# Routing tokens to experts batch by batch instead of all four batches at once

**Trace summary.** One profiled execution on the slowest core, in us unless ns is written; L12 is line 12 of the kernel. 1 busy time (PEld: TensorE's weight loads), 2 busy tenths in 40 slices (PEclk: granted clock), 3 DMA queues, 4 the chain that ended last, 5 costly groups with the idle time before them and its releaser, 6 DMA issues. The chain is left out here.

```text
span 2330.0 us, 49563 instructions
## 1 busy us (share of the span) xinstructions
PE 1777.5 (76%) x19286; PEld 1376.8 (59%) x19287; DVE 1274.7 (55%) x2702; ACT 883.9 (38%) x1819; POOL 406.1 (17%) x404
## 2 busy tenths in 40 slices
PE   8999956656788857999984099984884669962895
PEld 8999922312576634344444099973564569962794
DVE  6565559589455466777735022224886665543232
ACT  6555535254000033677762033324441224411341
POOL 0000005326000020000001612221000445503121
PEclk9999968879799978899995599997787555575898
DMA  5110000000000015112106211114110230024112
GB/s 173 35 31 19 1 13 0 0 1 0 1 0 0 0 33 130 26 44 49 38 4 249 68 45 51 51 40 107 17 29 6 68 69 0 2 70 189 43 50 91
DMA packets 115081, 107.30 MB, mean 46 GB/s; under 512 B 53091, under 2 KB 104352, under 8 KB 114338
## 3 DMA queue, kind: packets, MB, share of 16 engines
q1 hardware_dynamic: 107970, 92.18, 14.4%
q0 software_dynamic: 6720, 13.80, 1.8%
q10 hardware_dynamic: 288, 0.00, 0.0%
HBM read 78.78 MB, written 34.67 MB: 49 GB/s over the span
## 5 line engine op out<-in xcount | busy, mean ns | idle before, releaser
L374 PE MATMUL img_out<-img_w,img_feat 128*128 128x192 f32 x1728 | 284.8, 329 | 12.5 <-ACT img_feat L352 9.2
L374 PEld LDWEIGHTS img_out<-img_w,img_feat 128*128 128x128 f32 x1728 | 284.3, 192 | 12.4 <-ACT img_feat L352 8.8
L1271 DVE TENSOR_REDUCE att_peak<-att_bank 128x1 f32<-128x512 f32 x240 | 153.2, 683 | 40.1 <-PE att_bank L1378 38.7
L1325 ACT ACTIVATE att_probs<-att_bank 128x512 f32<-128x512 f32 x240 | 132.1, 611 | 71.2 <-PE att_bank L1390 71.0
L297 DVE SCALAR_TENSOR_TENSOR img_rest<-img_x,img_back,img_whole 128x1024 f32<-128x1024 f32 x60 | 77.0, 1283 | 119.9 <-ACT img_whole L339 119.9
L448 POOL TENSOR_TENSOR txt_read<-txt_state,txt_c_row 128x1536 f32<-128x1536 f32 x32 | 110.0, 3437 | 167.5 <-DVE txt_state L516 167.5
L1378 PE MATMUL att_bank<-values_k,values_q 96*128 96x512 bf16 x480 | 122.9, 321 | 9.4 <-DVEq L1264 6.4
L615 PE MATMUL txt_bank<-txt_read,all_ident 128*128 128x512 f32 x192 | 103.5, 681 | 32.5 <-POOL txt_read L448 32.4
L1390 PE MATMUL att_bank<-values_q,values_k 99*128 99x512 bf16 x480 | 114.3, 304 | 1.9 <-ACT att_probs L1325 1.0
L516 DVE TENSOR_TENSOR_SCAN txt_state<-txt_decay,txt_bank 128x1536 f32<-128x1536 f32 x32 | 107.3, 3352 | 1.1
L1876 PE MATMUL moe_slots_bank<-moe_w,moe_slots_hT 128*128 x576 | 101.8, 327 | 0.7 <-DVE moe_slots_y L1812 0.7
(11 more groups left out here) (431 smaller groups left out, 4015.2 us busy)
## 6 DMA issues: line engine op xcount, KB each, us to landing
moe_w<-in_moe_w SPq DMA_DIRECT2D x16, 576.0 KB
ffn_w<-in_ffn_w SPq DMA_DIRECT2D x16, 576.0 KB
qk_rows<-qk_parts SPq DMA_DIRECT2D x8, 720.0 KB, 6.2
values_q<-qk_rows SPq DMA_DIRECT2D x72, 80.0 KB, 2.8
values_k<-qk_rows SPq DMA_DIRECT2D x72, 80.0 KB, 3.1
img_x<-in_x SPq DMA_DIRECT2D x20, 256.0 KB, 2.9
moe_x_rows<-in_moe_blank SPq DMA_DIRECT2D x1, 4632.0 KB, 17.0
moe_slots_x<-moe_x_rows SPq DMA_DIRECT2D x48, 96.5 KB, 1.9
```

Of the source, the lines that this page charges most:

```text
L374: ins = nc.tensor.matmul(out[:, t, 0:C], feat[:, g % RING, part, t * P:(t + 1) * P], w[:, k, :], start=(k == 0), stop=(k == KTILES - 1))
L1271: ring.take(nc.vector.tensor_reduce(peak[:, j, s, 0:1], bank[:, slot, :], AX.X, ALU.max))
L1325: ring.take(nc.scalar.activation(probs[:, m % KEEP, j, 0:UNIT], bank[:, slot, :], ACT.Exp, scale=float(D) ** -0.5))
```

**Old kernel.**

| | us |
|---|---|
| time, median of 3 runs | 2328.84 |
| range of the runs | 2322.32 to 2333.43 |
| the profiled execution's own time | 2331.74 |
| its span in the trace | 2330.0 |
| TensorE busy in it | 1777.5 |
| VectorE busy | 1274.7 |
| ScalarE busy | 883.9 |
| GpSimd busy | 406.1 |

**Reference program.**

```python
logits = xf @ Wrouter
topk_w, topk_idx = jax.lax.top_k(logits, K)
topk_w = jax.nn.softmax(topk_w.astype(jnp.float32), axis=-1).astype(x.dtype)
we = jnp.zeros((N, E), x.dtype).at[jnp.arange(N)[:, None], topk_idx].add(topk_w)
...
h = jax.nn.gelu(xf @ W1e, approximate=False)
return (acc + we_e[:, None] * (h @ W2e), None)
```

**Patch.** Both routings go batch by batch. Normalized rows are written straight into the buffer that is scattered; for k = 2 this buffer has a second copy of each row, made by ScalarE, with its own home column. Choices, counts and places are computed for one batch at a time, and expert slots are given out as the counts come: an expert keeps its partly filled slot from batch to batch, and takes new ones from the next free slots. So an expert's slots need not be consecutive any more, and the table of experts by slot is worked out from the ends of 32 pieces (4 batches times 8 experts) instead of 8. GpSimd scatters a batch's rows when their places are known. The loops over the batches are unrolled. The core of the diff:

```diff
-        xn = m.sbuf("xn", [P, TILES, C + 1])
+        xn = m.sbuf("xn", [P, k, TILES, C + 1])
...
                 fill(nc, pool, set_up, ((ones[:, :], 1.0), (z.xT[CH:CH + 1, :, :], 1.0)))
-                pool.sem_inc(kept, 1)
-                with pool.Fori(0, B) as b:
-                    pool.wait_ge(z.xn_ready, b * TB + TB)
-                    pool.sem_inc(pool_own, 1)
-                    nc.gpsimd.tensor_copy(xn[:, bass.ds(b * TB, TB), 0:C], z.xn[:, :, :]).then_inc(copied, 1)
-                    pool.wait_ge(copied, b + 1)
-                    pool.wait_ge(z.psum_ready, b + 1)
-                    pool.sem_inc(kept, 1)
+                pool.wait_ge(home_ready, k)
                 pool.wait_ge(blank_in, 16)
-                pool.wait_ge(where_ready, 1)
-                for j in range(k):
-                    pool.wait_ge(home_ready, j + 1)
-                    pool.sem_inc(pool_own, 1)
-                    for t in range(TILES):
-                        nc.gpsimd.indirect_dma_start(out=x_rows, out_offset=bass.IndirectOffsetOnAxis(ap=where[:, j, t:t + 1], axis=0),
-                                                     in_=xn[:, t, :], in_offset=None).then_inc(scattered, 16)
-                    pool.wait_ge(scattered, 16 * (j + 1) * TILES)
+                for b in range(B):
+                    pool.wait_ge(where_ready, b + 1)
+                    for j in range(k):
+                        if j == 1:
+                            pool.wait_ge(copied, b + 1)
+                        for t in range(b * TB, (b + 1) * TB):
+                            nc.gpsimd.indirect_dma_start(out=x_rows, out_offset=bass.IndirectOffsetOnAxis(ap=where[:, j, t:t + 1], axis=0),
+                                                         in_=xn[:, j, t, :], in_offset=None).then_inc(scattered, 16)
+                pool.wait_ge(scattered, 16 * k * TILES)
...
+                def normalize(b):
+                    norm_rows(nc, dve, own, z, lambda s: src[:, b * TB + s, :], b, lambda s: xn[:, 0, b * TB + s, 0:C])
+
+                def choose(b):
+                    dve.wait_ge(logits_psum, b + 1)
+                    mine = logits[:, of(b), :]
+                    step.step(nc.vector.tensor_copy(mine, bank[:, LOGITS + b % 2, 0:TB * NARROW].rearrange("p (s e) -> p s e", s=TB)[:, :, 0:E]))
+                    step.count(nc.vector.tensor_tensor(above[:, :, :, :], other(mine), this(mine), ALU.is_gt))
+                    step.step(nc.vector.tensor_tensor(ties[:, :, :, :], other(mine), this(mine), ALU.is_equal))
+                    step.step(nc.vector.tensor_tensor(ties[:, :, :, :], ties[:, :, :, :],
+                                                      before[:, :, :].unsqueeze(1).to_broadcast([P, TB, E, E]), ALU.mult))
+                    step.step(nc.vector.tensor_tensor(above[:, :, :, :], above[:, :, :, :], ties[:, :, :, :], ALU.add))
+                    step.step(nc.vector.tensor_reduce(rank[:, :, :], above[:, :, :, :], AX.X, ALU.add))
+                    for j in range(k):
+                        step.count(nc.vector.tensor_scalar(chosen[:, j, of(b), :], rank[:, :, :], float(j), None, ALU.is_equal))
+                    step.wait()
+                    if k == 2:
+                        nc.vector.tensor_tensor(either[:, :, :], chosen[:, 0, of(b), :], chosen[:, 1, of(b), :], ALU.add).then_inc(chosen_ready, 1)
+                    else:
+                        nc.vector.tensor_copy(either[:, :, :], chosen[:, 0, of(b), :]).then_inc(chosen_ready, 1)
+
+                def place(b):
+                    dve.wait_ge(counted, b + 1)
+                    step.step(nc.vector.tensor_copy(last_tile[:, b, :, 1:].rearrange("p e t -> p t e"),
+                                                    bank[:, TOTAL, 0:TB * E].rearrange("p (t e) -> p t e", t=TB)))
+                    step.step(nc.vector.tensor_tensor_scan(ahead[:, b].rearrange("p e t -> p (e t)"), keep[:, :, :].rearrange("p e t -> p (e t)"),
+                                                           last_tile[:, b].rearrange("p e t -> p (e t)"), 0.0, ALU.mult, ALU.add))
...
+                    step.step(nc.vector.tensor_tensor_scan(first_slot[:, b, :], keep_slots[:, :], added[:, b, :], 0.0, ALU.mult, ALU.add))
...
+                    nc.vector.tensor_copy(where[:, :, of(b)], row_f[:, :, :]).then_inc(where_ready, 1)
...
+                def experts_by_slot():
+
+                    ends = first_slot[0:1, :, 1:].unsqueeze(1).to_broadcast([1, slots, B, E])
+                    step.count(nc.vector.memset(expert_f[:, :], 0.0))
+                    step.step(nc.vector.tensor_tensor(passed[:, :, :].rearrange("o s (b e) -> o s b e", b=B), ends,
+                                                      slot_no[:, :].unsqueeze(2).unsqueeze(3).to_broadcast([1, slots, B, E]), ALU.is_le))
+                    step.step(nc.vector.tensor_reduce(expert_f[:, 2:], passed[:, :, :], AX.X, ALU.add))
...
+                for j in range(k):
+                    nc.vector.tensor_scalar(xn[:, j, :, C], home[:, :], float(j * B * N), None, ALU.add).then_inc(home_ready, 1)
+                choose(0)
+                for b in range(B):
+                    if b + 2 < B:
+                        normalize(b + 2)
+                    place(b)
+                    if b + 1 < B:
+                        choose(b + 1)
                 if k == 2:
-
-                    dve.wait_ge(scattered, 16 * TILES)
-                    nc.vector.tensor_scalar(xn[:, :, C], home[:, :], float(B * N), None, ALU.add).then_inc(home_ready, 1)
+                    shares()
+                experts_by_slot()
...
+                def columns(b):
+                    act.wait_ge(z.psum_ready, b + 1)
+                    if b >= 1:
+                        act.wait_ge(logits_psum, b)
+                    copy_transposed(nc, bank, z.xT, z.xT_ready, *((ln[:, 0, :], ln[:, 1, :]) if k == 2 else ()))
+                    if k == 2:
+                        act.wait_ge(z.xn_ready, TB * (b + 1))
+                        nc.scalar.activation(xn[:, 1, of(b), 0:C], xn[:, 0, of(b), 0:C], ACT.Copy).then_inc(copied, 1)
+
+                root(nc, act, z, 0)
+                root(nc, act, z, 1)
+                act.wait_ge(loaded, LOADED)
+                columns(0)
+                columns(1)
+                for b in range(2, B):
                     root(nc, act, z, b)
-                    act.wait_ge(loaded, LOADED)
-                    act.wait_ge(z.psum_ready, b + 1)
-                    copy_transposed(nc, bank, z.xT, z.xT_ready, *((ln[:, 0, :], ln[:, 1, :]) if k == 2 else ()))
+                    columns(b)
...
+                def products(b):
+                    pe.wait_ge(z.xn_ready, TB * (b + 1))
+                    if b >= 1:
+                        pe.wait_ge(z.xT_ready, COPIES * b)
+                    transpose_rows(nc, pe, lambda s, c: xn[:, 0, b * TB + s, c * CH:(c + 1) * CH], ident, bank, z.psum_ready)
+                    pe.wait_ge(z.xT_ready, COPIES * (b + 1))
+                    if b == 0:
+                        pe.wait_ge(loaded, LOADED)
                     for s in range(TB):
                         for c in range(2):
-                            out = bank[:, bass.ds(b + LOGITS, 1), s * NARROW:(s + 1) * NARROW].rearrange("p o e -> p (o e)")
-                            ins = nc.tensor.matmul(out, z.xT[rows_of(c, k == 1), c, s * P:(s + 1) * P],
+                            ins = nc.tensor.matmul(bank[:, LOGITS + b % 2, s * NARROW:(s + 1) * NARROW], z.xT[rows_of(c, k == 1), c, s * P:(s + 1) * P],
                                                    wr[rows_of(c, k == 1), c, :], start=(c == 0), stop=(c == 1))
                     ins.then_inc(logits_psum, 1)
 
-                pe.wait_ge(chosen_ready, 1)
-                mask = either[:, :, :].rearrange("p t e -> p (t e)")
-                nc.tensor.matmul(bank[:, EARLIER, 0:TILES * E], earlier[:, :], mask, start=True, stop=True)
-                nc.tensor.matmul(bank[:, TOTAL, 0:TILES * E], ones[:, :], mask, start=True, stop=True).then_inc(counted, 1)
+                def counts(b):
+                    pe.wait_ge(chosen_ready, b + 1)
+                    mask = either[:, :, :].rearrange("p t e -> p (t e)")
+                    nc.tensor.matmul(bank[:, EARLIER, 0:TB * E], earlier[:, :], mask, start=True, stop=True)
+                    nc.tensor.matmul(bank[:, TOTAL, 0:TB * E], ones[:, :], mask, start=True, stop=True).then_inc(counted, 1)
+
+                pe.wait_ge(set_up, 2)
+                products(0)
+                products(1)
+                for b in range(B):
+                    counts(b)
+                    if b + 2 < B:
+                        products(b + 2)
```

More of the change, by code:

```diff
@@ L1504, in route_tokens @@
     slots = slots_for(k)
+    PIECES = B * E
     with Memory(nc, f"{name}_route") as m:
@@ L1515, in route_tokens @@
         logits = m.sbuf("logits", [P, TILES, E])
-        above = m.sbuf("above", [P, TILES, E, E])
-        ties = m.sbuf("ties", [P, TILES, E, E])
```

(129 more changed lines are left out.)

**Predicted.** GpSimd's scatters were taken to bound the first routing and VectorE the second once scatters start after the first batch. Savings of 26 to 27 and about 8.5 us, together 35, gave 2294 us, between 2282 and 2309.

**Effect.** The kernel now needs 1.6% less time.

| | before | after |
|---|---|---|
| time, median of 4 runs each, us | 2325.85 | 2291.28 |
| range of the runs, us | 2322.32 to 2333.43 | 2289.35 to 2292.51 |
| span of the profiled execution, us | 2330.0 | 2288.8 |

The ratio is 0.9844, with a 95% interval of 0.982 to 0.9868: the kernel became 1.6% faster, by 34.6 us.

A forecast was written before the change was run, and what follows sets the result against it.

The forecast's parts named there:

- the tail of a routing is GpSimd's scatters: Both routings: GpSimd hands out rows last, 40 scatters then 20, 1.28 us apart; the slots start only after the last.
- starting them after the first batch moves their end by as much as the start moves: First routing: first rows at about 1252, GpSimd stays the limit, scatters end at 1303 instead of 1330.
- The first routing's saving: First routing: scatters beginning after the first batch end 26 to 27 us sooner.
- first rows at about 1252: First routing: from 1235.9, the first batch's choice (3.5), counts, one normalization (4.3) and placing steps (4.5) precede the first rows.
- 51 us of scatters: First routing: GpSimd needs ten times 1.28 us, so 12.8 a batch, and ends at 1252 + 51 = 1303.
- The second routing's saving: Second routing: last rows placed near 2142, scatters done near 2148.5 instead of 2157, about 8.5 us saved.
- VectorE as the limit: Second routing: five scatters take 6.4 us, less than VectorE's batch, so VectorE sets the pace.
- VectorE's time for a batch: Both routings: VectorE's work on one batch, put at about 12.5 us.
- nothing else moves: Outside the routings: number of slots and their work stay the same; extra copy and longer expert table are hidden.
- The way to a longer time: Routings: scatters need 2.1 us instead of 1.28 beside weights' load and busy VectorE; kernel 2345 us; chance of slower 0.03.
- the 33 of the first routing: First routing: scatters of 2.1 us each instead of 1.28 would take 33 us back.

**Why the prediction was right, with two sizes off and one loss left out.**

**That the tail of a routing is GpSimd's scatters, and that starting them after the first batch moves their end by as much as the start moves.** Right, and it is the main cause of the gain. The two routings took 85.7 and 66.0 us instead of 115.8 and 79.3, 43.4 us together. With the scatters held back until all batches were placed, and everything else of the change left in, they took 116.1 and 84.5 us and the kernel 2342.22 us, 0.5% more than the kernel before in the same rounds (interval 0.3% to 0.7%), while the kernel after took 1.6% less. That run kept the loss in the scan that is told below, 10 us, and its second routing was 5 us longer than before, partly by a lower clock: going batch by batch saves nothing by itself, and the whole gain is the overlap.

**The first routing's saving, said to be 26 to 27 us from first rows at about 1252.** Under-sized: 30.1. From the first normalization to the first scatter 29.7 us were said (1252 less 1222.27), and 27.8 were measured; then 51 us of scatters were said and 52.2 measured. The first scatter came 1.9 us sooner than said, and the scatters took 1.2 us longer; what was left out is the edge of the stage. Before, VectorE's first normalization began 1.72 us after the stage's first load was issued, as it waited for a signal from GpSimd behind its two fills; after, it began 0.04 us after it. And from the last scatter to the first load of the slots it took 5.7 us instead of 6.4.

**The second routing's saving, said to be 8.5 us with VectorE as the limit.** VectorE is the limit there, as said: GpSimd waited 4.69, 3.15 and 2.43 us between batches. But the saving was 13.3 us. The last rows were said to be placed 58.5 us after the first normalization, and that took 54.9; the earlier start gave another 1.7 us. VectorE's time for a batch had been put at 12.5 us; from one batch's places to the next it took 11.9, 9.3 and 8.5 us, as only the first of these spans still holds a normalization. These terms are the step that was mis-sized: 43.4 us were saved in the routings where 35 were said. The 13.3 us hang on the clock as well: the old second routing took 79.3 us at a granted clock of 0.63 up to its first scatter, and 82.2 us at 0.56 in a run of the kernel before that differed only by idle increments far ahead of it.

**That nothing else moves ("the number of slots and their work stay the same").** True of the slots, 234.4 and 234.5 us up to the combine, but not of the program. The scan of the delta attention, which the change doesn't touch, took 158.3 us instead of 148.2. The cause is where its loop stands in TensorE's program: the unrolled first routing puts about 200 more instructions ahead of it. With 57 idle semaphore increments, for which nothing waits, ahead of the loop, so that it stands 256 instructions from its old place, the scan of the kernel after took 147.8 us; with 199 ahead of it in the kernel before, it took 158.3 us there, and that kernel became 10.1 us slower. That 34.6 us were measured where 35 were forecast is therefore luck: an under-sized saving and an unforeseen loss of nearly the same size met, and 43.4 less 10.1 are 33.3. The other stages, of both signs, make up the 7.9 us by which the two traces differ beyond that. Their code is the same in both kernels, and they vary by some us from one execution to the next; for the projection the clock shows why, for the others that stays open.

**The way to a longer time: scatters of 2.1 us each beside the weights' load and a busy VectorE.** It came in a trace amount: no run shows 2.1 us but for a single scatter, and of the 51 us between 2294 and 2345 the forecast worked out only the 33 of the first routing. The starts of the 40 scatters are 1.31 us apart instead of 1.28, the slowest took 1.65 us while VectorE compared two operands of 1536 elements, and the longest landing was 6.4 us instead of 2.8. The Trainium skill, "GPSIMD Engine Reference", section Specifications, has GpSimd's access to SBUF shared with VectorE, with contention where a VectorE instruction has two SBUF inputs; that scatter is such a case, and with the scatters held back one took 2.28 us beside the same comparison. That the contention is the cause is not shown, as a step of the choice with two such inputs (0.54 us, at 1256.43) ran beside a scatter of 0.97; the median of 971 ns shows how rarely scatters were slowed here.

**What to carry to other kernels.**

When an engine hands out work one transfer at a time and everyone waits for its last one, the time to gain is the start of its first: cut the work ahead of it into pieces, even if the pieces cost more in sum. Check for each stage which of the two sides then sets the pace, since with half the transfers the producer may be the slower one. And after unrolling code, look in the trace at loops far behind it: compare their time for one step with that of before, and where it has grown at the same clock, move the loop by idle instructions in a place where its engine waits anyway. Keep them few: 57 cost nothing here, and 256 made the stage 4.7 us longer.

**What the runs showed of the hardware.**

A loop's step can depend on where its code stands. The same scan step, with the same matmuls of 236 ns at the same clock, took 3.76 us in one place and 3.99 in another, over 38 turns of the loop 9 us, and with the first steps 10. The difference is a pause behind the first matmul after the jump back: the second one starts 0.26 us later in the four traces with the long step and 0.01 us later in the two with the short one, as the median over the steps. The Trainium skill, "Runtime: NRT & Kernel Launch", section Instruction fetch mechanics, says that instructions are refilled in blocks of 256 and that a taken branch to a target outside the pages at hand forces a fetch. It agrees with this case that a move by 256 left the step at 4.00 us and that a move by 57 changed it; that the pause is a fetch, no run here shows, a shorter period that divides 256 would fit these moves as well, and why one place is better than the other stays open.
